# Attention scores from two F32R parts in two row groups, and row maxima over two banks and one in turn

**Trace summary.** The page is one execution under the profiler, slowest core; times in us unless marked ns, Lnnn a source line. Parts: engine busy times, 40 slices in busy tenths (PEclk is TensorE's granted clock), DMA queues, the critical chain, the costliest instruction groups (busy, mean ns, idle before and its releaser), DMA issues. The chain is left out here.

```text
span 3879.9 us, 59438 instructions
## 1 busy us (share of the span) xinstructions
PE 3476.7 (90%) x20372; PEld 2069.6 (53%) x20373; DVE 2412.8 (62%) x3819; ACT 1634.1 (42%) x2048; POOL 534.0 (14%) x555
## 2 busy tenths in 40 slices
PE   6899999999999999978985999999999971699975
PEld 3233323232323233325654999999999971366644
DVE  5799989898989899926785444444444422244436
ACT  4266666666666666653231222222222220122210
POOL 0010000000000000011210111111111104200016
PEclk9699999999999999989997999999999985799987
DMA  3330000000000000020000000000000024111113
GB/s 120 108 104 19 17 18 17 18 17 18 17 18 17 18 17 17 1 82 0 0 0 23 1 0 0 0 0 0 0 0 0 0 84 162 56 46 46 44 50 115
DMA packets 81345, 123.47 MB, mean 32 GB/s; under 512 B 13936, under 2 KB 62576, under 8 KB 80768
## 3 DMA queue, kind: packets, MB, share of 16 engines
q1 hardware_dynamic: 71552, 94.82, 7.8%
q0 software_dynamic: 9600, 26.23, 2.0%
HBM read 76.95 MB, written 44.04 MB: 31 GB/s over the span
## 5 line engine op out<-in xcount | busy, mean ns | idle before, releaser
L491 DVE TENSOR_REDUCE top<-scores 128x1 f32<-128x512 f32 x2048 | 1318.8, 688 | 156.3 <-PE scores L550 154.1
L474 ACT ACTIVATE probs<-scoresT 128x1024 f32<-128x1024 f32 x1024 | 992.9, 1021 | 474.7 <-PE scoresT L561 471.9
L550 PE MATMUL scores<-kst,qst 96*128 96x512 bf16 x2048 | 728.9, 393 | 35.0 <-DMA kst<-k_parts 17.8
L561 PE MATMUL scoresT<-qst,kst 112*128 112x512 bf16 x2048 | 615.8, 382 | 14.5 <-issue 13.5
L576 PE MATMUL outT<-probs,vstage 128*32 128x512 f32 x4096 | 549.4, 609 | 0.7 <-ACT probs L474 0.7
L550 PEld LDWEIGHTS scores<-kst,qst 96*128 96x128 bf16 x2048 | 198.9, 97 | 633.8 <-DVE top L491 410.7
L561 PEld LDWEIGHTS scoresT<-qst,kst 112*128 112x128 bf16 x2048 | 199.4, 99 | 218.8 <-ACT probs L474 22.9
L414 POOL TENSOR_TENSOR qst<-mostT,delta 16x2048 bf16<-16x2048 bf16 x32 | 129.9, 4061 | 1129.9 <-ACT mostT L452 1129.9
L576 PEld LDWEIGHTS outT<-probs,vstage 128*32 128x32 f32 x4096 | 80.8, 108 | 213.5 <-issue 210.6
L1121 DVE COPY attn<-B 128x1024 f32<-128x1024 f32 x32 | 39.2, 1224 | 208.5 <-PE B L1246 208.5
L1668 DVE TENSOR_TENSOR m_h<-m_first,e_b 128x512 f32<-128x512 f32 x72 | 49.8, 692 | 181.1 <-PE m_first L1715 181.1
(11 more groups left out here) (281 smaller groups left out, 5259.5 us busy)
## 6 DMA issues: line engine op xcount, KB each, us to landing
qst<-q_parts SPq DMA_DIRECT2D x192, 64.0 KB, 2.2
kst<-k_parts SPq DMA_DIRECT2D x192, 64.0 KB, 2.2
e_w<-in_L_ffn_W SPq DMA_DIRECT2D x3, 4096.0 KB, 26.5
sorted_x<-zeros SPq DMA_DIRECT2D x1, 9216.0 KB, 28.9
m_x<-sorted_x SPq DMA_DIRECT2D x72, 128.0 KB, 2.0
sorted_y<-m_y POOLq DMA_DIRECT2D x72, 128.0 KB, 2.0
q_parts<-parts SPq DMA_DIRECT2D x24, 256.0 KB, 2.4
k_parts<-parts SPq DMA_DIRECT2D x24, 256.0 KB, 3.2
```

The costliest lines, as they stand in the source:

```text
L474: nc.scalar.activation(probs[:, kt % RING, 1024 * half:1024 * half + 1024], scoresT[:, half], ACT.Exp).then_inc(p_ready, 1)
L491: v.reduce_max(top[:, par, t, quarter:quarter + 1], bank(use + quarter), AX.X).then_inc(m_used, 1)
L550: nc.tensor.matmul(bank(use), qst[0:STACK, j % RING, P * t:P * t + P], kst[0:STACK, j % RING, 512 * quarter:512 * quarter + 512], start=Tr ...
L561: last = nc.tensor.matmul(scoresT[:, half, 512 * q:512 * q + 512], kst[0:STACK + SHIFT, j % RING, P * kt:P * kt + P], qst[0:STACK + SHIFT, ...
```

**Timings so far.**

| what | value |
|---|---|
| median of 3 runs | 3885.61 us (3880.49 to 3892.26) |
| span of the profiled execution | 3879.9 us |
| TensorE matmul busy | 3476.7 us (90%) |
| VectorE busy | 2412.8 us (62%) |
| ScalarE busy | 1634.1 us (42%) |
| GpSimd busy | 534.0 us (14%) |

**Computes.**

```python
x = x + _pos_encoding(S, d, yellow)[None, :, :]
def proj(W, b):
    return (x @ W.T + b).reshape(B, S, N_HEADS, D_K).transpose(0, 2, 1, 3)
Q, K, V = (proj(Wq, bq), proj(Wk, bk), proj(Wv, bv))
logits = jnp.einsum('bhqd,bhkd->bhqk', Q, K) / scale
logits = logits * scale_matrix
attn = jax.nn.softmax(logits, axis=-1)
out = jnp.einsum('bhqk,bhkd->bhqd', attn, V) * (1.0 + yellow * eps_adaptive)
```

**Modification.** Q and K are split into two F32R parts in place of three bf16 parts, and three products (48 rows) in place of six. The stack lies twice in SBUF, at partition 0 and at partition 64: the queries' first half in one and second half in the other, the keys in both. Transposed scores come as two matmuls, one from each row group; maxima blocks come by turns as a pair from both row groups into two banks (22 turns), reduced by one instruction, and as a single block into one bank (20 turns; the other two uses of that bank are for the turned maxima and the turned output). The shift is one row per row group, written by a DMA from the turned maxima, in place of sixteen rows written by GpSimd. The addition of `bo` moves from the attention to the projections.

```diff
-PARTS = 3
-STACK = 6 * DK
+PARTS = 2
+STACK = 3 * DK
+HALF = 64
...
-                        nc.scalar.activation(parts[:, g % 2, w, 0], qkf[:, w], ACT.Copy).then_inc(p1, 1)
-                    for w in range(2):
-                        act.wait_ge(r1, 2 * n - 1 + w)
-                        nc.scalar.activation(parts[:, g % 2, w, 1], qkf[:, w], ACT.Copy).then_inc(p2, 1)
+                        nc.scalar.activation(parts[:, g, w, 0], qkf[:, w], ACT.Copy).then_inc(p1, 1)
...
-                        v.tensor_tensor(qkf[:, w], qkf[:, w], parts[:, g % 2, w, 0], ALU.subtract).then_inc(r1, 1)
-                    for w in range(2):
-                        dve.wait_ge(p2, 2 * n - 1 + w)
-                        v.tensor_tensor(parts[:, g % 2, w, 2], qkf[:, w], parts[:, g % 2, w, 1],
-                                        ALU.subtract).then_inc(p3, 1)
+                        v.tensor_tensor(parts[:, g, w, 1], qkf[:, w], parts[:, g, w, 0].bitcast(F32),
+                                        ALU.subtract).then_inc(p2, 1)
...
-Q_PARTS, K_PARTS = (0, 0, 0, 1, 1, 2), (0, 1, 2, 0, 1, 0)
+Q_PARTS, K_PARTS = (0, 0, 1), (0, 1, 0)
...
-        scores = ps("scores", [P, 3, 512])
+        twos, ones = ps("search_twos", [P, 2, 512]), ps("search_ones", [P, 512])
...
+        TWOS = 22
+        SEARCHES = 2 * TWOS
+        MOST_TURN, OUT_TURN = 0, 8
+        ONES = TWOS - 2
+        HALVES = 2 * TPB
+        AHEAD = 8
+        def searches(h):
+            return range(SEARCHES * h // HALVES, SEARCHES * (h + 1) // HALVES)
...
+            def shift(s, j):
+                sp.wait_ge(mostT_cast, s + 1)
+                for g in range(2):
+                    row = qst[HALF * g + STACK:HALF * g + STACK + 1, j, :].bitcast(F32)
+                    sp.dma_start(row.rearrange("o (t q) -> o t q", q=P),
+                                 mostT[TPB // 2 * g:TPB // 2 * g + TPB // 2, :].bitcast(F32)).then_inc(shift_in, 16)
...
-                    v.reduce_max(top[:, par, t, quarter:quarter + 1], bank(use + quarter), AX.X).then_inc(m_used, 1)
+                    v.reduce_max(top[:, par, at, quarter:quarter + 1], ones[:], AX.X).then_inc(one_used, 1)
+                else:
+                    dve.wait_ge(two_ready, TWOS * s + turn + 1)
+                    both = top[:, par].rearrange("p (g t) c -> p g t c", g=2)[:, :, t, quarter]
+                    v.reduce_max(both, twos[:], AX.X).then_inc(two_used, 1)
...
+                if single:
+                    one = one_of(turn)
+                    free_one(s, turn)
+                    g = one % 2
+                    nc.tensor.matmul(ones[:], qst[HALF * g:HALF * g + STACK, j % RING, P * t:P * t + P],
+                                     kst[HALF * g:HALF * g + STACK, j % RING, keys], start=True, stop=True).then_inc(one_ready, 1)
+                else:
+                    wait(pe, two_used, TWOS * s + turn)
+                    for g in range(2):
+                        last = nc.tensor.matmul(twos[:, g], qst[HALF * g:HALF * g + STACK, j % RING, P * t:P * t + P],
+                                                kst[HALF * g:HALF * g + STACK, j % RING, keys], start=True, stop=True)
+                    last.then_inc(two_ready, 1)
...
+                for g in range(2):
+                    last = nc.tensor.matmul(scoresT[:, half, 512 * g:512 * g + 512],
+                                            kst[HALF * g:HALF * g + STACK + 1, j % RING, P * kt:P * kt + P],
+                                            qst[HALF * g:HALF * g + STACK + 1, j % RING, 512 * half:512 * half + 512],
                                             start=True, stop=True)
...
+                        for i in searches(at):
+                            if is_block(i):
+                                if not is_last(r, j + more - 1):
+                                    search(s + more, r, j + more, i)
...
+                        key_scores(s, j, h)
+                        if h % 2:
+                            if kt:
+                                weigh_values(s, j, kt - 1)
...
-        mem.qst = sb(heads, "qst", [P, 4, SEQ], BF16)
-        mem.kst = sb(heads, "kst", [P, 4, SEQ], BF16)
+        mem.qst = sb(heads, "qst", [P, 4, SEQ // 2], F32R)
+        mem.kst = sb(heads, "kst", [P, 4, SEQ], F32R)
```

More of the change, by code:

```diff
@@ L95, in embed_and_project @@
         spare = mem.attn[:, :, :, :].rearrange("p s t d -> p (s t d)")
-        angle, turns, reduced = (spare[:, SEQ * i:SEQ * i + SEQ].rearrange("p (t f) -> p t f", f=P) for i in range(3))
+        room = [spare[:, SEQ * i:SEQ * i + SEQ] for i in range(4)]
+        angle, turns, reduced = (room[i].rearrange("p (t f) -> p t f", f=P) for i in range(3))
         scal = sb("scal", [P, 8])
[L99 to L102, removed]
+        x0T, qkf = (room[i].rearrange("p (j k t) -> p j k t", j=2, k=KD) for i in range(2))
+        x0 = room[3].rearrange("p (j t d) -> p j t d", j=2, d=D)
+        parts = sb("parts", [P, 2, 2, PARTS, KD, 512], F32R)
         pT, pQ, pK, pV = (ps(n, [P, KD, 512]) for n in ("pT", "pQ", "pK", "pV"))
@@ L111, in embed_and_project @@
         q_out, k_out, v_out = sem("a_q_out"), sem("a_k_out"), sem("a_v_out")
-        p1, r1, p2, p3 = (sem(f"a_{n}") for n in ("p1", "r1", "p2", "p3"))
+        p1, p2 = (sem(f"a_{n}") for n in ("p1", "p2"))
         stored = [sem(f"a_stored{j}") for j in range(2)]
@@ L138, in store @@
                     b, slot = pair // 2, (2 * pair + g) % GT
-                    sp.wait_ge(p3, 4 * pair + 2 * g + 2)
+                    sp.wait_ge(p2, 4 * pair + 2 * g + 2)
                     for w, scratch in ((0, io.q_parts), (1, io.k_parts)):
@@ L332, in attend @@
         RING = 4
-        AHEAD = 4
         qst, kst = mem.qst, mem.kst
-        probs = sb("probs", [P, RING, SEQ])
+        probs = sb("probs", [P, RING, QB, 512])
         top = sb("top", [P, 2, TPB, QB])
         most = sb("most", [P, TPB])
-        mostT = sb("mostT", [SHIFT, P], BF16)
+        mostT = sb("mostT", [TPB, P], F32R)
         oT = sb("oT", [P, 512])
@@ L359, in rounds, with ahead, tile_and_quarter, is_first @@
             body(ROUNDS - 1)
[L361 to L374, removed]
+        TWOS = 22
+        SEARCHES = 2 * TWOS
+        MOST_TURN, OUT_TURN = 0, 8
+        ONES = TWOS - 2
+        one_of = lambda turn: turn - (turn > MOST_TURN) - (turn > OUT_TURN)
+        HALVES = 2 * TPB
+        AHEAD = 8
+        def ahead(h):
+            return 1 + (h + AHEAD) // HALVES, (h + AHEAD) % HALVES
+        def searches(h):
+            return range(SEARCHES * h // HALVES, SEARCHES * (h + 1) // HALVES)
+        def tile_and_quarter(turn, single):
+            n = TWOS + one_of(turn) // 2 if single else turn
+            return n // QB, n % QB
         def is_last(r, j, of=PAIRS - 1):
             return isinstance(r, int) and RING * r + j >= of
+        def is_first(r, j):
+            return isinstance(r, int) and RING * r + j == 0
         block = ctx.enter_context(nc.Block())
@@ L383, in load @@
             def load(s, j):
[L384 to L387, removed]
+                for g in range(2):
+                    for i, part in enumerate(Q_PARTS):
+                        rows = io.q_parts.rearrange("s b f t -> s (b f) t")
+                        sp.dma_start(qst[HALF * g + DK * i:HALF * g + DK * i + DK, j, :].bitcast(F32),
+                                     rows[part, ds(DK * s, DK), SEQ // 2 * g:SEQ // 2 * g + SEQ // 2]).then_inc(loaded[j], 16)
+                    for i, part in enumerate(K_PARTS):
+                        rows = io.k_parts.rearrange("s b f t -> s (b f) t")
+                        sp.dma_start(kst[HALF * g + DK * i:HALF * g + DK * i + DK, j, :].bitcast(F32),
+                                     rows[part, ds(DK * s, DK), :]).then_inc(loaded[j], 16)
+            def shift(s, j):
[4 more added lines that the diff above has]
+                                 mostT[TPB // 2 * g:TPB // 2 * g + TPB // 2, :].bitcast(F32)).then_inc(shift_in, 16)
             for j in range(RING):
                 load(j, j)
-            sp.dma_start(bo[:], io.bo).then_inc(bo_in, 16)
             sp.wait_ge(zeros_ready, 1)
@@ L395, in _ @@
                          zeros[:, :].unsqueeze(1).to_broadcast([P, MAX_TILES, D])).then_inc(cleared, 16)
+            shift(0, 0)
             def body(r):
                 for j in range(RING):
+                    if not is_last(r, j):
+                        shift(RING * r + j + 1, (j + 1) % RING)
                     if not is_last(r, j, PAIRS - RING):
[L401 removed]
+                        sp.wait_ge(e_ready, HALVES * (RING * r + j + 1))
                         load(RING * r + j + RING, j)
@@ L447, in _, with cast_most @@
         def _(act):
-            def cast_most(s, use=MOST_USE):
+            def cast_most(s):
                 act.wait_ge(mostT_ready, s + 1)
-                wait(act, shift_ready, s)
-                nc.scalar.activation(mostT[:], bank(use)[0:SHIFT, 0:P], ACT.Copy, scale=-1.0).then_inc(mostT_cast, 1)
```

(180 more changed lines are left out.)

58 lines of the change are left out of this document (22 added, 36 removed).

**Effect.** New time over old: 1.0148, so slower.

The changed kernel takes 3943.52 us (median of 4 runs, 3933.50 to 3953.99) where the kernel before takes 3886.78 us. The ratio is 1.0148, 95% interval 1.0127 to 1.0169: slower by 57 us.

A forecast was written before the change was run, and what follows sets the result against it. VectorE was to become the bound at 38.3 us per head pair, 43 with stalls and round losses against 48.0 before; 5 us over 31 pairs saved 155, less 15 for weight loads, giving 3,745 us, range 3,680 to 3,850.

The forecast's parts named there:

- The F32R parts and two row groups make TensorE's work shorter: First layer's attention: with two row groups at once, TensorE needs about 32 us per head pair, where it had about 41.
- The sum of 32 us per pair: TensorE per head pair: 42 fills and 32 key-score pairs at about 0.25 us, 16 value steps at 0.86.
- The sums for the kernel before: TensorE in the attention before the change: about 2.8 us per key tile, and about 41 us per head pair.
- VectorE needs 38.3 us per head pair: Attention: 22 long reductions at 1.14 us and 20 short at 0.60 make 37.1 us, with small operations 38.3.
- A stall of 0.3 us per key tile, and so 43 us per pair: Attention: one buffer of each kind, value step between fills; 0.3 us stall per key tile plus today's round losses, 43 us.
- The kernel before takes 48.0 us per pair: Attention before the change: 667 row maxima in 500 us put a head pair of 64 blocks at 48.0 us.
- the 43 us hold what each turn of the loop loses: Attention: the 43 us per head pair were said to include what each round loses today.
- The start was put at no change: Projections before the attention: bound by f32 matmuls, they gain only the last group's tail, which larger stores spend again.
- 15 us were taken off for the longer weight loads of F32R: Taken off the attention's 155 us saving, because weight loads are longer in F32R: 15 us.
- The slower rival: row groups that do not overlap, 3,935 us: Attention: TensorE keeps 41 us, loses a look-ahead bank, a pair takes about 49.5 us, 3,935 in all; slower 0.14.
- The pairs were to save 155 us: First layer's attention: 5 us saved per head pair over 31 pairs, 155 us.

**Why the prediction was wrong.**

The prediction was 3,745 us (3,680 to 3,850) and the kernel took 3943.5, slower by 57 us. **The main cause is the new turns of the maxima, two banks and one, with one buffer of each kind.** With the rest of the change kept and three single banks in rotation put back, in the order of work that goes with them, the kernel took 3836.8 us, 0.9876 of the kernel before. So the parts, the row groups and the shift by transfer gain 46 us, and the bank turns cost 107 (the kernel before took 3882.8 us beside that run).

- *The F32R parts and two row groups make TensorE's work shorter.* Right. At the same granted clock of 0.50, two key-score matmuls took 0.63 us from two row groups and 1.05 us when both were read from one. TensorE's busy time in a head pair fell from 46.2 to 41.0 us. The Trainium skill, in "TensorE: Matmul & The Clock Gate", section "The mechanism", shows matmuls of different row groups overlapping, each starting about 4 ns behind the one before. This trace agrees on the overlap, with 0.63 us for two beside 0.62 or 0.63 for one; 4 ns is less than its rows resolve. The sum of 32 us per pair was low in one term: it has 0.86 us for a value step, and one keeps TensorE from the next fill for 0.99 us (1615.33 to 1616.32). The sums for the kernel before do not go together either: 2.8 us per key tile make 45 us per pair, and the prediction goes on with 41.
- *VectorE needs 38.3 us per head pair.* Nearly right: it is busy 39.9 us. The reductions do not always follow each other at the steps assumed (1.14 and 0.60 us); behind a single bank the next long one often starts only 0.68 us later, since its banks have just been filled.
- *A stall of 0.3 us per key tile, and so 43 us per pair.* This is the step that failed. A pair took 47.3 us at full clock, and VectorE waited 7.3 us of it, about 0.45 us for each of 16 value steps. The estimate saw one step of about 1 us between fills; in the order of the change the key scores stand there as well, and the bank that VectorE wants next can be filled only after both. VectorE then holds one filled buffer, 0.68 us of work when the pair of banks comes next and 1.23 us when the single bank does, and it ran dry in both cases. With the key scores moved away a pair took 46.1 us at full clock, though that kernel as a whole took 4029.5 us, at a granted clock of 0.84 over the attention in place of 0.94. With three banks but only one block filled ahead a pair took 54.2 us, with two ahead 44.5, the work being the same. So the number of filled banks in hand sets the pace here, and neither TensorE's total nor VectorE's total does.
- *The kernel before takes 48.0 us per pair, and the 43 us hold what each turn of the loop loses.* The 48.0 is about right as an average: the output copies are 47.8 us apart up to the last two, and 46.4 at full clock, since every four pairs, where the program jumps back in its loop, one takes about 54 us. But 38.3 us and 16 stalls of 0.3 us already make 43.1, so this loss was put at nothing for the changed kernel. There one pair in four took about 54 us too, and the average was 49.0.
- *The start was put at no change: what the projections gain, the larger stores were to spend.* The first output came 27 us later, at 271.1 us for 244.0. The first maxima were ready 11 us later. From 140 to 200 us TensorE was busy 31.4 us (52.3 before), at a granted clock of 0.50 (0.52 before). From 200 to 260 us the granted clock was 0.61, where it had been 1.00, and at half clock VectorE waited about 2 us behind a step (1.92 and 2.05 us at 225 and 229 us). With three banks TensorE was busy 46.8 us in the first of these stretches, the clock was 0.90 in the second, and the first output came at 250.3 us. So 21 of the 27 us belong to the bank turns too; where the other 6 come from was not tried, nor the clock by itself.
- *15 us were taken off for the longer weight loads of F32R.* A load for the score blocks takes 0.19 us where it took 0.10; what that costs a pair was not tried by itself.
- *The slower rival: row groups that do not overlap, 3,935 us.* Its time was almost the measured one, by a mechanism that was not at work: that closeness is chance. With all matmuls in one row group the kernel, which then leaves out half of the scores, took 5353.7 us, at half clock throughout the attention.

The miss is about 200 us. The pairs were to save 155 us and lost 35, which makes 190; the start adds 27, and the 15 us taken off count the other way.

**What to carry to other kernels.**

When two engines hand banks to each other in program order, count what the consumer has in hand when the longest uninterruptible stretch of the producer comes up, and compare the two times; sums of busy time say nothing about it. Merging two small buffers into one large one saves the fixed cost per instruction and takes away a place to be ahead. Here VectorE's busy time was 39.9 us per head pair with the merged banks and 40.8 with three single ones, so 0.9 us was saved. A measured average per iteration holds what the loop loses at each turn (here 1.4 us per pair, 47.8 against 46.4), and a sum of instruction times does not; a forecast that subtracts the one from the other counts that loss as a gain.

**What was not expected of the hardware.**

In the run with all score matmuls on one row group (48 or 49 rows), TensorE was busy 99% of the stretch from 1,000 to 2,000 us and the granted clock was 0.50, the lower of its two levels, all the while. From two row groups, at 87% busy (two head pairs of the changed kernel, 1,599 to 1,693 us), it was 1.00. What kept the clock down was not tried.

Kernels that differ only in the order of TensorE's work also had quite different clocks: 0.94 over the attention as the change has it, 0.90 with the value step right behind the single bank, 0.84 with key scores between pair and single and the step behind the single.
